# Six and six: stack transfers shared by two queues, and rows of x copied four batches at a time

## Chip, cores and metric

The kernel runs on one core of a Trainium2 chip. A core has a matrix engine (TensorE, PE in the profile), a vector engine (VectorE, DVE), a scalar engine (ScalarE, ACT), a general engine (GpSimd, POOL) and SyncE (SP), which here does nothing but issue transfers. Each engine works through its own instructions in order and waits on semaphores. SyncE and ScalarE each have a queue of transfers of their own; in the profile the issues on them stand as SPq and ACTq. The metric is the device time of one execution in microseconds, lower is better.

## What is computed

The input x has 16 batches of 128 x 256. A self-attention with 8 heads of 16 channels, whose mask is cond, is followed by a mixture of 8 experts of which each row takes the best one, and the result is added to x.

```python
q = transpose(x) @ Wq.T                       # per batch: 256 positions x 128 channels
scores = einsum('bhqd,bhkd->bhqk', qh, qh) / sqrt(16)
logits = (scores * cmask + (1 - cmask) * -1e30) * rmask
h = transpose((softmax(logits) @ qh) @ Wo.T)  # batch x 128 x 256
expert, weight = best of softmax over the top two of h @ router_w.T
out = x + weight * (silu(h @ gate_w.T) * (h @ up_w.T)) @ down_w.T
```

## The kernel before

**Attention.** The loop runs over steps s, one batch enters per step, and each engine has its own copy of the loop with the work of several batches woven into the eight heads of a step. q is masked and split by GpSimd into three bf16 parts (make_parts, line 267) so that products of parts give scores of float precision. A batch's stack (lines 381 to 385) holds for each head 96 rows: six slots of 16 channels, each slot one of the three parts, for a left side (side 0) and a right side (side 1). Filling it takes twelve transfers of 64 KB, parts to stack, each with 16 on the semaphore stack_in; line 384 issues them. There are five stacks in a ring and four sets of parts; need_parts (line 387) waits for the parts and for the stack to be free.

TensorE multiplies each stack twice. scores_for_max (line 520), at step s for batch s, feeds a maximum on VectorE (line 831). scores_for_exp (line 532) runs two steps later, with the maxima as further rows of the stack, and feeds the exponential on ScalarE (line 710). Then come the products with the values (line 544), their turning (line 554), the context (line 565) and the output projection (line 573), which stands last in a step. Line 516 waits for all twelve transfers of the batch.

**Who issues what.** SyncE, in step s (lines 458 to 470): the loads of x and cond for batch s + 5, the stack transfers of batch s + 2 (stack_parts: six of side 0 and two of side 1), the mask row of the stack (line 415), the finished row of batch s - 5 to DRAM (write_row, line 426, which waits for its gate), the copy of x of batch s - 2 beside it (write_x, line 429, from DRAM to DRAM), and one load of expert weights (line 434, 438 or 441). Batch 1 has its own lines: six transfers by each engine. Step 0 issues batch 2 from line 451.

ScalarE, in step s, runs for each head h first the exponential of batch s - 2 (from step 2 on), then at h = 0, 2, 4 and 6 one of the other four transfers of batch s + 2. Its further work in a step: copy_hidden at h = 0, copy_products (line 717) at h = 1, copy_q (line 695) of batch s + 3 at h = 2, write_max (line 738, the transfer of the maxima) at h = 3, exp_gap and copy_v at h = 5, copy_context (line 723) at h = 6. copy_q leads on to make_parts on GpSimd, write_max to scores_for_exp of the next step, copy_context to the output projection.

**Routing and experts.** After the attention the tokens are ranked by expert, a table of indices is made, and GpSimd gathers 23 tiles of 128 rows from rows_dram (line 363) and scatters the results (line 359). Before the first gather GpSimd waits for all rows (h_out), all copies of x (x_out) and the table (take_made), lines 347 to 350.

Of the kernel before, what the change touches and what calls it, by code (L numbers as in the profile page):

```python
# [15 lines left out]
P = 128  # L16
# [24 lines left out]
def adaln_ffn(nc, x, cond, wqT, woT, routerT, guT, dnT, out):  # L41
    B, D, T = x.shape
# [13 lines left out]
    XROW = HL + 1  # L56
    ROW = XROW + T
# [5 lines left out]
    with ctx:  # L63
# [3 lines left out]
        def sem(name):  # L67
            return ctx.enter_context(nc.semaphore(name))
# [7 lines left out]
        rows_dram = nc.dram_tensor("rows_dram", [TOK, ROW], F32, kind="Internal").ap()  # L76
# [94 lines left out]
        x_out = sem("x_out")  # L171
# [66 lines left out]
        def there(b):  # L238
            return 0 <= b < B
# [12 lines left out]
        def _(pool):  # L252
# [93 lines left out]

            for k in range(3):
                pool.wait_ge(h_out[k], 16 * len(range(k, B, 3)))
            pool.wait_ge(x_out, 16 * B)
            pool.wait_ge(take_made, 1)  # L350
            out_rows = out.rearrange("b d t -> (b d) t")

# [16 lines left out]
        def load_x(eng, b):  # L369
            if b >= NX:  # L370
                eng.wait_ge(q_done, b - NX + 1)
            eng.dma_start(x_sb[:, b % NX, :], x[b]).then_inc(x_in[b % NX], 16)  # L372

        def load_cond(eng, b):
            if b == NCOND:
                eng.wait_ge(first_masked, 1)
            elif b > NCOND:
                eng.wait_ge(qm_made, b - NCOND)
            eng.dma_start(cond_all[:, b % NCOND, :], cond[b:b + 1, :].to_broadcast([P, T])).then_inc(cond_all_in[b % NCOND], 16)  # L379

        def stack_part(eng, b, side, slot):

            part = (LEFT, RIGHT)[side][slot]
            eng.dma_start(stack[b % NSTACK][slot:ROWS:6, side, :, :],  # L384
                          parts[:, b % NPARTS, part, :]).then_inc(stack_in[b % NSTACK], 16)

        def need_parts(eng, b):
            if b == 0:
                eng.wait_ge(first_parts, 2)
            else:  # L390
                eng.wait_ge(parts_made, 2 * b)
            if b >= NSTACK:
                eng.wait_ge(s2_done, NH * (b - NSTACK + 1))

        def stack_first(eng, side):

            eng.wait_ge(first_hi, 1)
            for slot in range(6):
                if (LEFT, RIGHT)[side][slot] == 0:
                    stack_part(eng, 0, side, slot)  # L400
            for part in (1, 2):
                eng.wait_ge(first_parts, part)
                for slot in range(6):
                    if (LEFT, RIGHT)[side][slot] == part:
                        stack_part(eng, 0, side, slot)

        @block.sync
        def _(sp):
            def read_mask(b):
                k = b % NSTACK  # L410
                if b == 0:
                    sp.wait_ge(mask_made, 2)
                if b < NSTACK:
                    sp.wait_ge(rows_made, b + 1)
                sp.dma_start(stack[k][ROW_MASK:ROW_MASK + 1, :, :, :], mask2[b:b + 1, :, :, :]).then_inc(mask_in[k], 16)  # L415

            def stack_parts(b):
                need_parts(sp, b)
                for slot in range(6):
                    stack_part(sp, b, 0, slot)  # L420
                for slot in range(2):
                    stack_part(sp, b, 1, slot)

            def write_row(b):
                sp.wait_ge(gate_made, b + 1)
                sp.dma_start(rows_dram[b * P:(b + 1) * P, 0:XROW], h_sb[:, b % 3, :]).then_inc(h_out[b % 3], 16)  # L426

            def write_x(b):
                sp.dma_start(rows_dram[b * P:(b + 1) * P, XROW:ROW], x[b]).then_inc(x_out, 16)  # L429

            def load_experts(i):
                if i < 8:
                    k, e = i // 4, i % 4 * 2
                    sp.dma_start(gu_sb[:, k, e:e + 2, :],  # L434
                                 guT[e:e + 2, k * P:(k + 1) * P, :].rearrange("e p i -> p e i")).then_inc(experts_in, 16)
                elif i < 12:
                    e = (i - 8) * 2
                    sp.dma_start(dn_sb[:, e:e + 2, :], dnT[e:e + 2, 0:P, :].rearrange("e i t -> i e t")).then_inc(experts_in, 16)
                else:
                    e = (i - 12) * 4  # L440
                    sp.dma_start(dn2_sb[:, e:e + 4, :], dnT[e:e + 4, P:I, :].rearrange("e i t -> i e t")).then_inc(experts_in, 16)

            for b in range(4):
                load_x(sp, b)
            stack_first(sp, 0)
            load_x(sp, 4)
            load_cond(sp, 4)
            need_parts(sp, 1)
            for slot in range(6):
                stack_part(sp, 1, 0, slot)  # L450
            stack_parts(2)
            for b in range(3):
                read_mask(b)
            sp.dma_start(wo_sb[:, :], woT).then_inc(wo_in, 16)
            sp.dma_start(turn_rt[:, 0, P:CX], routerT[0:P, :]).then_inc(router_in, 16)
            sp.dma_start(turn_rt[:, 1, 0:E], routerT[P:2 * P, :]).then_inc(router_in, 16)

            for s in range(STEPS):
                if there(s + 5):
                    load_x(sp, s + 5)  # L460
                    load_cond(sp, s + 5)
                if s >= 1 and there(s + 2):
                    stack_parts(s + 2)
                    read_mask(s + 2)
                if there(s - 5):
                    write_row(s - 5)
                if there(s - 2):
                    write_x(s - 2)
                if 0 <= s - 2 < N_EXPERT_DMAS:
                    load_experts(s - 2)  # L470
            write_row(B - 1)
# [212 lines left out]
        def _(act):  # L684
            a = nc.scalar

            def copy_q(b):
                act.wait_ge(q_done, b + 1)
                if b == 0:
                    act.wait_ge(first_masked, 1)  # L690
                if b > NQ:
                    act.wait_ge(qm_made, b - NQ)
                if b >= NQ:
                    act.wait_ge(v_done, b - NQ + 1)
                a.copy(q_sb[:, b % NQ, :], q_home(b)[:, 0:T]).then_inc(q_copied, 1)  # L695
# [10 lines left out]
            def exponential(b, h):  # L706
                act.wait_ge(s2_done, NH * b + h + 1)
                if h % HG == 0 and b > 0:
                    act.wait_ge(pv_done, NG * (b - 1) + h // HG + 1)
                a.activation(probs[:, h, :, :].rearrange("p k t -> p (k t)"), bank[2 + h % 2][:, 0:NT * T], ACT.Exp,  # L710
                             scale=float(DK) ** -0.5).then_inc(exp_done, 1)

            def copy_products(b):
                act.wait_ge(pv_done, NG * (b + 1))
                if b > 0:
                    act.wait_ge(pvT_done, b)
                a.copy(pv_sb[:, :, :].rearrange("p g t -> p (g t)"), bank[PV][:, :]).then_inc(pv_copied, 1)
# [7 lines left out]
            def copy_hidden(b):  # L725
                act.wait_ge(h_done, b + 1)
                if b >= 3:
                    act.wait_ge(h_out[b % 3], 16 * (b // 3))
                a.copy(h_sb[:, b % 3, 0:HL], bank[POST][:, 0:HL]).then_inc(h_copied, 1)
# [28 lines left out]
            for s in range(STEPS):  # L758
                for h in range(NH):
                    if there(s - 2):  # L760
                        exponential(s - 2, h)
                    if h % 2 == 0 and there(s + 2):
                        if h == 0:
                            need_parts(act, s + 2)
                        stack_part(act, s + 2, 1, 2 + h // 2)
                    if h == 0 and there(s - 4):
                        copy_hidden(s - 4)
                    if h == 1 and there(s - 3):
                        copy_products(s - 3)
                    if h == 2 and there(s + 3):  # L770
                        copy_q(s + 3)
                    if h == 3 and there(s - 1):
                        write_max(s - 1)
                    if h == 5 and there(s - 4):
                        exp_gap(s - 4)
                    if h == 5 and there(s):
                        copy_v(s)
                    if h == 6 and there(s - 3):
                        copy_context(s - 3)
# [224 lines left out]
```

## Time and profile before

| | us |
|---|---|
| median of 3 runs | 264.11 (263.59 to 264.68) |
| the profiled execution | 265.08 |
| its span, first to last instruction | 263.3 |

| engine | busy us | share of the span |
|---|---|---|
| TensorE | 223.3 | 85% |
| VectorE | 142.9 | 54% |
| ScalarE | 134.4 | 51% |
| GpSimd | 114.8 | 44% |

Issuing a transfer does not count as busy, so SyncE is not in the table: its queue has to be read from the timeline. TensorE's busy time is modelled for pipelined products. The attention takes the first 172 us, routing about 14, the experts the rest. The busy share is a mean over these stages.

### The profile page before, as it was taken

The page shows a single profiled execution, that of the slowest core. Times are in us where ns is not written, and L with a number is a line of the kernel's source. Part 1 is how long each engine was busy: PE and PEld are TensorE (multiplying, and loading weights), DVE is VectorE, ACT ScalarE, POOL GpSimd, SP SyncE. Part 2 cuts the span into 40 slices and gives each one's busy share as a digit, 9 for nine tenths or more (in the row PEclk, how much of TensorE's full clock was granted, in tenths as well). Part 3 has the DMA queues.
Part 4 walks back from the last instruction along what each step waited for, and adds up shares of the span by engine and source line. Part 5 has one row for each costly group of instructions (what it writes and reads, how often), then busy time and mean ns, then how long its engine had stood idle before and what let it go on. Part 6 is the DMA issues. An engine that isn't in the chain of part 4 may idle for free.

```text
span 263.3 us, 5356 instructions
## 1 busy us (share of the span) xinstructions
PE 223.3 (85%) x1697; PEld 144.6 (55%) x1697; DVE 142.9 (54%) x364; ACT 134.4 (51%) x321; POOL 114.8 (44%) x213
## 2 busy tenths in 40 slices
PE   6999889899788988799989999601899999989970
PEld 5988466566464666367556654301565565645530
DVE  3778657787684886678778832283032332222320
ACT  2421758687674776577767888320243333333410
POOL 4847544753350552353310010055737575757341
PEclk9999999999997999989999999955699999999995
DMA  5783757486566567475644531001724434344100
GB/s 161 175 196 97 190 127 192 118 200 172 135 199 189 140 191 204 115 199 164 173 119 130 174 93 43 33 30 46 204 98 134 132 109 117 115 112 120 57 18 0
DMA packets 44923, 34.38 MB, mean 131 GB/s; under 512 B 5900, under 2 KB 42911, under 8 KB 44896
## 3 DMA queue, kind: packets, MB, share of 16 engines
q1 hardware_dynamic: 31120, 20.61, 29.2%
q0 software_dynamic: 2944, 8.24, 10.7%
q10 hardware_dynamic: 10832, 5.20, 7.7%
q8 instruction: 14, 0.23, 0.4%
q14 instruction: 13, 0.11, 0.1%
HBM read 16.91 MB, written 7.28 MB: 92 GB/s over the span
## 4 chain that ended last, share of the span: by engine, by line
SPq 45%; PE 35%; issue 7%; DMA 5%; POOL 3%; DVE 2%; ACT 1%; another core or an unknown queue 1%; ACTq 0%; POOLq 0%; DVEq 0%
SPq L384 29%; PE bank L646 11%; PE bank L666 5%; PE bank L544 3%; SPq L415 3%; PE bank L664 3%; PE bank L637 3%; SPq L379 3%; SPq L372 3%; PE bank L532 2%; SPq L429 2%; SPq L434 2%; PE bank L520 2%; DMA stack<-parts 2%; SPq L426 2%
## 5 line engine op out<-in xcount | busy, mean ns | idle before, releaser
L831 DVE TENSOR_REDUCE row_max<-bank 128x2 f32<-128x512 f32 x128 | 85.0, 687 | 34.0 <-PE bank L520 33.7
L710 ACT ACTIVATE probs<-bank 128x512 f32<-128x512 f32 x128 | 76.1, 599 | 34.0 <-PE bank L532 31.5
L520 PE MATMUL bank<-stack 96*128 96x256 bf16 x256 | 50.2, 278 | 12.0 <-DMA stack<-parts 12.0
L532 PE MATMUL bank<-stack 99*128 99x256 bf16 x256 | 49.7, 276 | 0.2
L520 PEld LDWEIGHTS bank<-stack 96*128 96x128 bf16 x256 | 20.5, 99 | 33.4 <-DMA stack<-parts 16.1
L544 PE MATMUL bank<-probs,v_sb 128*32 128x256 f32 x512 | 35.5, 396 | 0.2 <-ACT probs L710 0.2
L273 POOL TENSOR_TENSOR qm<-q_sb,cond_all 128x256 f32<-128x256 f32 x15 | 11.0, 732 | 53.7 <-ACT q_sb L695 48.1
L359 POOL DMA_INDIRECT out<-y_sb,put_i x23 | 23.2, 1007 | 24.2 <-DVE y_sb L977 18.7
L646 PE MATMUL bank<-gu_sb,gotT 128*128 x92 | 32.6, 479 | 0.0
L969 DVE SCALAR_TENSOR_TENSOR act_sb<-silu,got,bank 128x176 f32<-128x176 f32 x23 | 9.1, 398 | 40.2 <-ACT silu L795 32.3
L532 PEld LDWEIGHTS bank<-stack 99*128 99x128 bf16 x256 | 24.2, 98 | 6.9 <-ACT probs L710 2.2
L363 POOL DMA_INDIRECT got<-rows_dram,take_i x23 | 22.5, 980 | 9.2 <-issue 6.7
L789 ACT COPY gotT<-bank 128x256 f32<-128x256 f32 x23 | 8.6, 372 | 29.8 <-PE bank L637 20.6
L544 PEld LDWEIGHTS bank<-probs,v_sb 128*32 128x32 f32 x512 | 13.5, 110 | 13.2 <-issue 4.0
L646 PEld LDWEIGHTS bank<-gu_sb,gotT 128*128 128x128 f32 x92 | 16.4, 199 | 5.7 <-issue 0.8
L500 PE MATMUL bank<-ident 128*128 128x128 f32 x122 | 17.8, 288 | 1.6 <-POOL ident L257 1.6
L977 DVE TENSOR_TENSOR y_sb<-bank,got 128x256 f32<-128x256 f32 x23 | 9.8, 424 | 16.5 <-PE bank L666 7.7
L795 ACT ACTIVATE silu<-bank 128x176 f32<-128x176 f32 x23 | 7.3, 318 | 22.0 <-PE bank L646 17.1
L301 POOL TENSOR_TENSOR earlier<-earlier,onehot 128x8 bf16<-128x8 bf16 x16 | 3.2, 199 | 34.3 <-DVE onehot L867 34.3
L500 PEld LDWEIGHTS bank<-ident 128*128 128x128 f32 x122 | 16.1, 202 | 1.9 <-POOL ident L257 1.6
L637 PE MATMUL bank<-ident,got 128*128 128x128 f32 x46 | 10.7, 317 | 6.7 <-DMA got<-rows_dram,take_i 6.1
L666 PE MATMUL bank<-dn_sb,actT 48*128 x46 | 16.0, 428 | 0.0
(113 smaller groups left out, 298.9 us busy)
## 6 DMA issues: line engine op xcount, KB each, us to landing
stack<-parts SPq DMA_DIRECT2D x124, 64.0 KB, 2.5
stack<-parts ACTq DMA_DIRECT2D x68, 64.0 KB, 2.7
gu_sb<-in_guT SPq DMA_DIRECT2D x8, 352.0 KB, 4.1
rows_dram<-h_sb SPq DMA_DIRECT2D x16, 132.5 KB, 2.0
x_sb<-in_x SPq DMA_DIRECT2D x16, 128.0 KB, 3.9
rows_dram<-in_x SPq DMA_DIRECT2D x16, 128.0 KB, 2.7
cond_all<-in_cond SPq DMA_DIRECT2D x12, 128.0 KB, 4.1
dn_sb<-in_dnT SPq DMA_DIRECT2D x4, 256.0 KB, 3.6
```

What stands on the lines that cost most here:

```text
L359: g.indirect_dma_start(out_rows, bass.IndirectOffsetOnAxis(ap=put_i[:, m:m + 1], axis=0), y_sb[c][:, :], None, bounds_check=TOK - 1, oob_i ...
L363: g.indirect_dma_start(got[c][:, :], None, rows_dram[:, :], bass.IndirectOffsetOnAxis(ap=take_i[:, n:n + 1], axis=0)).then_inc(got_in[c], 16)
L384: eng.dma_start(stack[b % NSTACK][slot:ROWS:6, side, :, :], parts[:, b % NPARTS, part, :]).then_inc(stack_in[b % NSTACK], 16)
L500: t_.matmul(bank[3][:, 0:P], ident[:, :], ident[:, :], start=True, stop=True)
L520: mm = t_.matmul(bank[h % 2][:, q * T:(q + 1) * T], stack[k][0:ROWS, 0, h, q * P:(q + 1) * P], stack[k][0:ROWS, 1, h, :], start=True, stop ...
L532: mm = t_.matmul(bank[2 + h % 2][:, q * T:(q + 1) * T], stack[k][0:ROWS2, 0, h, q * P:(q + 1) * P], stack[k][0:ROWS2, 1, h, :], start=True ...
L544: mm = t_.matmul(bank[PV][c * VC:(c + 1) * VC, g * T:(g + 1) * T], v_sb[:, b % NV, k, HG * g + c, :], probs[:, HG * g + c, k, :], start=(k ...
L637: mm = t_.transpose(bank[0][:, k * P:(k + 1) * P], got[c][:, at:at + P], ident[:, :])
L646: mm = t_.matmul(bank[1 + m2][:, 0:I2], gotT[:, m2, k, :], gu_sb[:, k, bass.ds(e, 1), :].rearrange("p a i -> p (a i)"), start=(k == 0), st ...
L666: t_.matmul(bank[4 + m2][:, 0:T], actT[0:IR, m2, 1, :], dn2_sb[:, bass.ds(e, 1), :].rearrange("p a t -> p (a t)"), start=False, stop=True) ...
L710: a.activation(probs[:, h, :, :].rearrange("p k t -> p (k t)"), bank[2 + h % 2][:, 0:NT * T], ACT.Exp, scale=float(DK) ** -0.5).then_inc(e ...
L831: v.tensor_reduce(row_max[:, b % 2, :, h:h + 1], bank[h % 2][:, 0:NT * T].rearrange("p (q k) -> p q k", q=NT), AX.X, ALU.max).then_inc(max ...
```

## The change

SyncE issues the six transfers of side 0 for batches 2 to 15, ScalarE the six of side 1, at heads 0 to 5 of the step. The copies of x to rows_dram are made by one transfer for four batches, in SyncE's steps 3, 7, 11 and 15, in place of one transfer per step from step 2 to step 17. GpSimd's wait counts four of them.

```diff
@@ gpsimd
-            pool.wait_ge(x_out, 16 * B)
+            pool.wait_ge(x_out, 16 * len(range(0, B, 4)))
@@ sync
                 need_parts(sp, b)
                 for slot in range(6):
                     stack_part(sp, b, 0, slot)
-                for slot in range(2):
-                    stack_part(sp, b, 1, slot)
             def write_x(b):
-                sp.dma_start(rows_dram[b * P:(b + 1) * P, XROW:ROW], x[b]).then_inc(x_out, 16)
+
+                sp.dma_start(rows_dram[b * P:(b + 4) * P, XROW:ROW], x[b:b + 4].rearrange("b d t -> (b d) t")).then_inc(x_out, 16)
                 if there(s - 5):
                     write_row(s - 5)
-                if there(s - 2):
-                    write_x(s - 2)
+                if s % 4 == 3 and there(s - 3):
+                    write_x(s - 3)
@@ scalar
                     if there(s - 2):
                         exponential(s - 2, h)
-                    if h % 2 == 0 and there(s + 2):
+                    if h < 6 and there(s + 2):
                         if h == 0:
                             need_parts(act, s + 2)
-                        stack_part(act, s + 2, 1, 2 + h // 2)
+                        stack_part(act, s + 2, 1, h)
```

## Rows read from the trace of the kernel before

**Rows 1.** The page's chain of work that ended last, share of the span by line.
```profile
SPq L384 29%; PE bank L646 11%; PE bank L666 5%; PE bank L544 3%; SPq L415 3%; PE bank L664 3%; PE bank L637 3%; SPq L379 3%; SPq L372 3%; PE bank L532 2%; SPq L429 2%; SPq L434 2%; PE bank L520 2%; DMA stack<-parts 2%; SPq L426 2%
```
**Rows 2.** SyncE's timeline, one step: start us, us, engine, line, operation, count.
```profile
71.03 0.47 SPq L372 DMA_DIRECT2D x_sb<-in_x  x1
...
72.09 6.49 SPq L384 DMA_DIRECT2D stack<-parts  x8
...
79.26 0.58 SPq L426 DMA_DIRECT2D rows_dram<-h_sb  x1
...
81.10 0.47 SPq L372 DMA_DIRECT2D x_sb<-in_x  x1
```
**Rows 3.** Who waited for whom: us in total, times, longest us.
```profile
PE bank L520 <- DMA stack<-parts: 12.0, 11, 2.1
```
**Rows 4.** TensorE's timeline; brackets: idle before, and what ended it.
```profile
33.99 0.39 PE L520 MATMUL bank<-stack 96*128 96x256 bf16 x2 [2.12 <-DMA stack<-parts]
...
42.17 0.38 PE L520 MATMUL bank<-stack 96*128 96x256 bf16 x2
...
49.88 0.61 PE L573 MATMUL bank<-cx_sb,wo_sb 128*128 128x264 f32 x2
...
136.61 0.39 PE L520 MATMUL bank<-stack 96*128 96x256 bf16 x2 [0.70 <-DMA stack<-parts]
...
143.81 0.61 PE L573 MATMUL bank<-cx_sb,wo_sb 128*128 128x264 f32 x2
...
144.72 0.39 PE L520 MATMUL bank<-stack 96*128 96x256 bf16 x2 [0.31 <-DMA stack<-parts]
```
**Rows 5.** Stretches: us, busy by engine, granted clock (PEclk), DMA share, GB/s.
```profile
60.20:69.90 9.70, 8.33 (x80) 5.51 (x80) 7.04 (x17) 6.56 (x14) 4.12 (x11) 1.00 0.62 162
80.00:90.00 10.00, 9.97 (x83) 6.24 (x84) 7.08 (x17) 6.61 (x14) 3.44 (x7) 0.83 0.63 171
```
**Rows 6.** Lines 384 and 429, min/median/max: issue in ns, landing in us.
```profile
L384 SPq DMA_DIRECT2D stack<-parts x124: 557/600/1980, 5.9 to 142.7; - x124
L384 ACTq DMA_DIRECT2D stack<-parts x68: 553/573/1807, 5.9 to 134.0; - x68
...
DMA to landing us min/median/max: 2.0/2.6/4.4
...
L429 SPq DMA_DIRECT2D rows_dram<-in_x x16: 496/531/676, 41.0 to 157.9; - x16
...
DMA to landing us min/median/max: 2.4/2.7/3.9
```
**Rows 7.** ScalarE's timeline of one step, from head 0's exponential on.
```profile
42.80 0.60 ACT L710 ACTIVATE probs<-bank 128x512 f32<-128x512 f32 x1 [0.29 <-PE bank L532]
...
45.63 0.37 ACT L695 COPY q_sb<-bank 128x256 f32<-128x256 f32 x1 [0.24 <-PE bank L485]
...
46.08 0.67 ACTq L738 DMA_DIRECT2D stack<-max_rows  x1
46.95 0.60 ACT L710 ACTIVATE probs<-bank 128x512 f32<-128x512 f32 x1 [0.28 <-PE bank L532]
...
47.61 0.60 ACT L710 ACTIVATE probs<-bank 128x512 f32<-128x512 f32 x1
48.10 0.20 ACT L733 ACTIVATE gap_e<-gap 128x1 f32<-128x1 f32 x1
...
48.53 0.60 ACT L710 ACTIVATE probs<-bank 128x512 f32<-128x512 f32 x1
...
49.22 0.38 ACT L723 COPY cx_sb<-bank 128x264 f32<-128x264 f32 x1
50.08 0.60 ACT L710 ACTIVATE probs<-bank 128x512 f32<-128x512 f32 x1 [0.48 <-PE bank L532]
```
**Rows 8.** ScalarE's timeline in steps 0 and 1, before the exponentials begin.
```profile
12.80 3.77 ACTq L384 DMA_DIRECT2D stack<-parts  x4
...
21.89 1.20 ACTq L738 DMA_DIRECT2D stack<-max_rows  x1
```

## The prediction

> **What bounds the kernel now.** I read the chain of waits first, because it says which engine's work ends last. One line of SyncE's queue, L384, the issue of a stack transfer, holds 29% of it, and the largest line of TensorE 11% [rows 1]. Then the timeline of SyncE's queue: a step of the batch loop is one closed row of issues. From one load of x to the next it takes 81.10 - 71.03 = 10.07 us, and eight stack transfers take 6.49 us of it, 0.81 us each, one of them with a stall; the median is 0.60 us [rows 2, 6]. Last, the timeline of TensorE: line 520, the first product of a batch, stands idle until stack transfers land. The waits add this up to 12.0 us in 11 places [rows 3, 4].
>
> What TensorE would need without that wait can be read in the same view. The step of batch 3 begins at 33.99 and that of batch 4 at 42.17 with no wait between: 8.18 us. Its output projection (L573) starts 7.71 us after the step does. Where no project_q is left it starts at 143.81 - 136.61 = 7.20 us, so a late step needs 8.18 - 0.51 = 7.67 us [rows 4]. Batch 15 begins only at 144.72. From 33.99 the ten steps of batches 3 to 12 and the two after them need 10 x 8.18 + 2 x 7.67 = 97.1 us and took 110.7 us. The 13.6 us between are what the change can win in this stretch. Part of them is clock: in two stretches, of which one stands, the granted clock fell to a mean of 0.83, that is 1.2 GHz for a part of the time, after TensorE had been idle for the stack; a quiet stretch shows 1.00, 2.4 GHz [rows 5].
>
> **The change part by part.** Two stack transfers per batch leave SyncE (batches 2 to 15), and three of four copies of x. Per step that is 2 x 0.60 to 2 x 0.81 us of stack issues and 3/4 x 0.53 = 0.40 us of x issues [rows 2, 6]. SyncE's step falls from 10.07 to between 8.05 and 8.47 us; where loads are over (from batch 13's transfers on) two issues of some 0.5 us fall away as well.
>
> A copy of x over 512 rows is not in the trace. Its issue is bounded by one row's price, 0.53 us, and four times that, 2.1 us [rows 6]. Issues of very different sizes (64 KB stack, 128 KB x) cost 0.60 and 0.53 us, so size hardly counts and I take 0.53. At 2.1 us SyncE's step grows by 0.4 us, to 8.9 at most. Its landing lies between 2.7 us and 4 x 2.7 = 10.8 us. Nobody waits for it before the gathers, where GpSimd waits for the index table anyway. What queues behind it is the expert load and the next step's stack transfers. SyncE is ahead by then: by the sums below batch 3's parts land at 31.6, three steps of 8.05, less the 0.58 of the row write that the early steps don't have yet [rows 2], put batch 6's at 54.0, and TensorE wants them at 33.4 + 3 x 8.42 = 58.7. A lead of 4.7 us, which grows, covers it, and I take nothing for it.
>
> ScalarE gets two more issues per step, at heads 0 to 5 instead of 0, 2, 4 and 6. An issue runs beside the exponential ahead of it. With an issue behind it, the next ScalarE instruction starts 0.66 us after an exponential (46.95 to 47.61), without one 0.49 us after (47.61 to 48.10) [rows 7]. So an issue that has a cover costs 0.17 us. At head 1 that is hidden: the copy of q two heads on waits 0.24 us for TensorE [rows 7]. At head 3 there is no cover for two issues: write_max (46.08, 0.67 us) already fills the time of that exponential. The new issue (0.57) goes ahead of it; write_max then ends at 46.08 + 0.57 + 0.67 = 47.32, and with a tenth for the handovers head 4's exponential starts at 47.44 in place of 46.95, 0.49 us late. Head 5's new issue adds 0.17, so head 6 starts at 49.20 instead of 48.53. There the issue falls away, and the context copy comes 0.49 us behind it, at 49.69 instead of 49.22, and ends at 50.07. The output projection waits for this copy; it started at 49.88 and now starts at about 50.12 [rows 4, 7]. Behind it on TensorE's queue stands the first product of the next batch. So each full step is **0.24 us** longer, 8.42 us. Bounds: nothing if ScalarE catches up, 0.5 us if all of head 4's delay goes through (head 6's second product needs that exponential, which ends at 48.04). Steps without project_q have 0.5 us less cover; there I take 0.3 us for batch 13, whose step still holds issues, 7.97, and 7.67 for batch 14. The delayed write_max lands before the next step; gap and value copies, 0.67 us late, have most of a step until they are needed.
>
> In steps 0 and 1 ScalarE's issues have no cover. Four took 3.77 us from 12.80 on, 0.94 each [rows 8]. In step 0 one more issue stands ahead of the copy of q for batch 3 and delays it by 0.94; GpSimd makes parts of that copy before it splits the first maxima, so TensorE's turn_max(0) is late by as much. In step 1 two more issues (0.6 each) stand ahead of write_max(0), which moves from 21.89 to about 24 [rows 8] and lands some 1 to 2 us after TensorE wants it in step 2. Batch 3's step could start at 33.99 - 2.12 = 31.87 as far as TensorE is concerned [rows 4]; with 1.5 us for this (bounds 0 and 2.5) it starts at **33.4**. SyncE allows that: four stack issues fewer by then, 4 x 0.60 = 2.4 us, put batch 3's landing at 31.6.
>
> **Sum.** Batch 15 begins at 33.4 + 10 x 8.42 + 7.97 + 7.67 = 133.2 instead of 144.72, **11.5 us** earlier. What follows, 118.6 us of last steps, routing and experts, stays: no stack transfer is issued in it, and its four single copies of x are not in its chain. The profiled execution took 265.08 us around a span of 263.3, so 253.6 us around 251.8. The median of the runs shown is 264.11, 0.97 below it, so the forecast is **252.6 us**. It counts on a quiet clock, as the waits for stacks that stood ahead of both drops should be gone from the loop.
>
> The Trainium skill speaks against spreading issues ("DMA: Bandwidth & Descriptors", section "Issuing engines are not separate DMA queues"): transfers of all issuers share the same 16 engines, and spreading them only saves the sequencer's issue time, usually small beside the transfer. The trace here shows the opposite proportion: issues take SyncE's whole step while the transfers keep the DMA engines 0.62 to 0.63 busy [rows 2, 5]. By the rule's ordinary case the time would stay at 264; it is the second rival below.
>
> **Rivals.**
> (a) ScalarE's delay is hidden and the start is early: 10 x 8.18 + 2 x 7.67 from 31.9 gives batch 15 at 129.0, so 15.7 us less, 248.4; with the late start 249.9. For it: each ScalarE step has waits of 0.29, 0.24, 0.28 and 0.48 us [rows 7]. Against it: the delay arises behind the first three and ends in a copy that TensorE waits for.
> (b) The transfers bound the loop, not the issues: nothing is won, 264. For it: the engines are the same and the bytes too. Against it: a share of 0.62 in a step of 9.70 us becomes 0.62 x 9.70 / 8.42 = 0.71 [rows 5].
> (c) SyncE stays the bound, or the stack behind a joined copy lands late: SyncE's step at 8.9 us gives 33.4 + 89 + 7.97 + 7.9 = 138.3, so 6.4 us less, 257.7. A landing 10.8 - 2.7 = 8.1 us later at the copy of step 3 eats the lead of 4.7 us and costs 3.4 us, the next one less: 256 to 258. The Trainium skill has a rule for this ("DMA: Bandwidth & Descriptors", "Queues, rings and completion order"): a completion increment lands only behind all earlier writes of its DMA engine, in every queue, so ScalarE's half would wait too. In the trace stacks land within 2.0 to 4.4 us with single copies among them [rows 6]; no run yet shows a large one.
> (d) Slower: ScalarE becomes the bound. It needs 8.18 less its four waits, 6.89 us a step [rows 4, 7], and 0.17 (head 1) + 0.77 (head 3, counted without head 4's wait) + 0.17 (head 5) - 0.17 (head 6) more after the change, 7.83. If an issue takes d instead of 0.57 us, six add 6 x (d - 0.57), now uncovered. At the 0.94 of steps 0 and 1 [rows 8] that is 10.05 us a step, batch 15 at about 151, **270.5**. It turns slower from d = 0.84, where eleven such steps of 9.47 use up the gain. Against it: the median on ScalarE's queue is 0.573 us over 68 issues [rows 6], with SyncE issuing without a pause beside it.
>
> **How the numbers follow.** Chances: the forecast (250.5 to 255.5) 0.60, (a) 0.15, (c) 0.14, (b) 0.05, (d) 0.06. The range leaves out (b), (d) and the far tip of (a): 248.5 to 258. Its ends also hold the bounds of the unknown costs: 0.5 us per step in place of 0.24 gives 255.2, and two clock drops of at most 10.00 - 8.18 = 1.8 us each [rows 4, 5] 256.2. A difference of 0.5% is about what a measurement of this kernel can tell from no change. Faster by more than that: 0.90; within: 0.04 (most of b); slower: 0.06.
>
> **What would show it.** SyncE's queue has idle time within the loop for the first time, and L384 on its queue drops out of the head of the chain, with TensorE's lines in its place. L520 no longer waits for stack transfers from batch 4 on. L573 waits for the context copy (L723) by 0.2 to 0.3 us in most steps. Steps of TensorE are 8.2 to 8.7 us apart, with no granted clock under 1.00 in the loop. ScalarE's issues stay at 0.55 to 0.6 us. Waits of L520 for stacks behind steps 3, 7 or 11 would speak for (c); steps above 9 us with ScalarE busy throughout, for (d).

## The result and the profile after

The changed kernel takes 257.25 us (median of 10 runs, 256.04 to 262.34) where the kernel before took 264.66 on the same chip: a ratio of 0.9728, 95% interval 0.9686 to 0.977. The forecast was 252.6 us with a range of 248.5 to 258.0. The time lies in the range, 4.65 us above the forecast, and 2.7% below the kernel before where 4.4% were forecast. The profiled execution took 256.64 us around a span of 254.9. From line 520 on, the code of the changed kernel stands one line lower than before, so L519 is scores_for_max, L531 scores_for_exp, L572 the output projection, L722 copy_context and L737 write_max.

The page's chain of work that ended last, by engine and by line, in the changed kernel:

```profile
PE 65%; SPq 9%; DMA 6%; issue 4%; ACT 4%; DVE 3%; POOL 3%; ACTq 2%; another core or an unknown queue 1%; POOLq 0%; DVEq 0%
PE bank L645 11%; PE bank L543 11%; PE bank L531 9%; PE bank L519 9%; SPq L384 6%; PE bank L665 5%; PE bank L572 4%; PE bank L663 3%; PE bank L636 3%; ACT probs L709 3%; PE bank L484 2%; PE bank L564 2%; PE bank L553 2%; DMA stack<-max_rows 2%; DMA cond_all<-in_cond 2%
```

L384 on SyncE's queue has fallen from 29% [rows 1] to 6%, and TensorE's own lines of the loop (L543, L531, L519) stand in its place. Who waited for whom (us in total, times, longest us) says the same, and names waits of TensorE that the loop did not have before; PEld is its load of weights for a product:

```profile
PEld bank L572 <- ACT cx_sb L722: 4.7, 11, 1.1
...
PE bank L572 <- ACT cx_sb L722: 1.7, 3, 0.8
...
PE bank L519 <- DMA stack<-parts: 1.0, 2, 0.7
...
PE bank L531 <- DMA stack<-max_rows: 0.3, 1, 0.3
```

In the kernel before, the first of these lines had a single wait, of the last batch, behind the loop's full steps:

```profile
PEld bank L573 <- ACT cx_sb L723: 0.7, 1, 0.7
```

The 12.0 us of waiting for stacks [rows 3] are down to 1.0; in their place TensorE waits for ScalarE's context copy in most steps and once for the maxima. From 93 us on SyncE itself waits for a free stack, 6.9 us in four places. SyncE's timeline (start us, us, engine, line, operation, count), with one step without and one with a joined copy of x:

```profile
62.28 0.50 SPq L372 DMA_DIRECT2D x_sb<-in_x  x1
62.82 0.48 SPq L379 DMA_DIRECT2D cond_all<-in_cond  x1
63.40 4.07 SPq L384 DMA_DIRECT2D stack<-parts  x6
...
69.26 0.57 SPq L372 DMA_DIRECT2D x_sb<-in_x  x1
...
76.46 0.56 SPq L428 DMA_DIRECT2D rows_dram<-in_x  x1
77.06 0.62 SPq L433 DMA_DIRECT2D gu_sb<-in_guT  x1
77.72 0.47 SPq L372 DMA_DIRECT2D x_sb<-in_x  x1
```

The steps take 6.98 and 8.46 us; over the eight from 31.72 to 92.10 the mean is 7.55, while the eight of the kernel before from 33.22 to 110.53 had a mean of 9.66. The joined copy's issue took 0.56 us here. Its line and that of the stacks (issue min/median/max in ns; landing in us):

```profile
L384 SPq DMA_DIRECT2D stack<-parts x96: 552/604/1773, 6.1 to 122.7; - x96
L384 ACTq DMA_DIRECT2D stack<-parts x96: 553/574/1452, 6.1 to 125.2; - x96
...
DMA to landing us min/median/max: 2.0/2.9/5.7
...
L428 SPq DMA_DIRECT2D rows_dram<-in_x x4: 538/550/1148, 45.6 to 136.4; - x4
...
DMA to landing us min/median/max: 4.7/5.2/5.8
```

TensorE's timeline, with the starts of steps that the argument needs, two output projections (L572) and a late second product (L531):

```profile
33.59 0.39 PE L519 MATMUL bank<-stack 96*128 96x256 bf16 x2 [0.27 <-DMA stack<-parts]
...
41.44 0.71 PE L572 MATMUL bank<-cx_sb,wo_sb 128*128 128x264 f32 x2
41.99 0.38 PE L519 MATMUL bank<-stack 96*128 96x256 bf16 x2
...
76.46 0.71 PE L572 MATMUL bank<-cx_sb,wo_sb 128*128 128x264 f32 x2 [0.84 <-ACT cx_sb L722]
...
86.26 0.39 PE L531 MATMUL bank<-stack 99*128 99x256 bf16 x2 [0.35 <-DMA stack<-max_rows]
...
135.64 0.38 PE L519 MATMUL bank<-stack 96*128 96x256 bf16 x2
```

An undisturbed step is 41.99 - 33.59 = 8.40 us long, against 8.18 before. The ten steps of batches 3 to 12 have 86.17 us between 33.59 and 119.76, a mean of 8.62, and two of them take 8.92 and 9.27. ScalarE's timeline of the undisturbed step, and of the end of the longest:

```profile
37.50 0.60 ACT L709 ACTIVATE probs<-bank 128x512 f32<-128x512 f32 x1
37.51 0.56 ACTq L384 DMA_DIRECT2D stack<-parts  x1
38.11 0.68 ACTq L737 DMA_DIRECT2D stack<-max_rows  x1
38.90 0.60 ACT L709 ACTIVATE probs<-bank 128x512 f32<-128x512 f32 x1 [0.80 <-PE bank L531]
...
41.00 0.39 ACT L722 COPY cx_sb<-bank 128x264 f32<-128x264 f32 x1
...
73.98 1.15 ACTq L384 DMA_DIRECT2D stack<-parts  x1
75.18 0.20 ACT L732 ACTIVATE gap_e<-gap 128x1 f32<-128x1 f32 x1 [0.93 <-issue]
...
76.03 0.38 ACT L722 COPY cx_sb<-bank 128x264 f32<-128x264 f32 x1
```

At head 3 the exponential covers the new issue, and write_max stands behind it uncovered: head 4's exponential starts 1.40 us after head 3's. At 73.98 one issue took 1.15 us instead of 0.57, and the chain through the context copy to L572 carries it on: that step is the one of 9.27 us. The last view is that of stretches, by TensorE's steps (us, busy by engine, granted clock, DMA share, GB/s):

```profile
41.99:50.70 8.71, 8.56 (x81) 5.51 (x80) 6.99 (x18) 6.53 (x15) 4.60 (x10) 1.00 0.74 206
50.70:59.34 8.64, 8.60 (x81) 5.44 (x80) 7.12 (x18) 6.54 (x15) 4.46 (x11) 1.00 1.03 244
...
77.01:85.53 8.52, 8.43 (x82) 5.51 (x81) 7.04 (x17) 6.45 (x14) 3.49 (x8) 1.00 0.94 230
```

The granted clock stays at 1.00, the 2.4 GHz level, in all of them: the drops to 0.83 [rows 5] are gone with the waits ahead of them. The DMA share rises to about 0.9 to 1.0 in the two steps that follow the joined copies of 45.56 and 76.46.

### The profile page after: what moved, and what is told of

It reads as the page before. It is cut to its first block, busy times and chain, and to the rows that moved or that the text cites. A ratio compares the mean times of both kernels' runs of the same rounds, so it can differ in the third digit from the quotient of the medians.

```text
span 254.9 us, 5344 instructions
## 1 busy us (share of the span) xinstructions
PE 222.9 (87%) x1697; PEld 143.5 (56%) x1697; DVE 143.2 (56%) x364; ACT 132.9 (52%) x321; POOL 114.7 (45%) x213
## 4 chain that ended last, share of the span: by engine, by line
PE 65%; SPq 9%; DMA 6%; issue 4%; ACT 4%; DVE 3%; POOL 3%; ACTq 2%; another core or an unknown queue 1%; POOLq 0%; DVEq 0%
PE bank L645 11%; PE bank L543 11%; PE bank L531 9%; PE bank L519 9%; SPq L384 6%; PE bank L665 5%; PE bank L572 4%; PE bank L663 3%; PE bank L636 3%; ACT probs L709 3%; PE bank L484 2%; PE bank L564 2%; PE bank L553 2%; DMA stack<-max_rows 2%; DMA cond_all<-in_cond 2%
## 5 line engine op out<-in xcount | busy, mean ns | idle before, releaser
L519 PE MATMUL bank<-stack 96*128 96x256 bf16 x256 | 49.5, 274 | 1.2 <-DMA stack<-parts 1.0
L531 PE MATMUL bank<-stack 99*128 99x256 bf16 x256 | 49.0, 273 | 1.2 <-ACT probs L709 0.5
L543 PE MATMUL bank<-probs,v_sb 128*32 128x256 f32 x512 | 34.3, 385 | 0.2 <-ACT probs L709 0.2
L645 PE MATMUL bank<-gu_sb,gotT 128*128 x92 | 33.3, 487 | 0.0
L519 PEld LDWEIGHTS bank<-stack 96*128 96x128 bf16 x256 | 20.9, 98 | 19.3 <-DVE row_max L830 10.5
L531 PEld LDWEIGHTS bank<-stack 99*128 99x128 bf16 x256 | 22.9, 97 | 9.3 <-ACT probs L709 3.3
L543 PEld LDWEIGHTS bank<-probs,v_sb 128*32 128x32 f32 x512 | 13.4, 109 | 12.7 <-issue 6.1
```

The source lines that it names most:

```text
L519: mm = t_.matmul(bank[h % 2][:, q * T:(q + 1) * T], stack[k][0:ROWS, 0, h, q * P:(q + 1) * P], stack[k][0:ROWS, 1, h, :], start=True, stop ...
L531: mm = t_.matmul(bank[2 + h % 2][:, q * T:(q + 1) * T], stack[k][0:ROWS2, 0, h, q * P:(q + 1) * P], stack[k][0:ROWS2, 1, h, :], start=True ...
L543: mm = t_.matmul(bank[PV][c * VC:(c + 1) * VC, g * T:(g + 1) * T], v_sb[:, b % NV, k, HG * g + c, :], probs[:, HG * g + c, k, :], start=(k ...
L645: mm = t_.matmul(bank[1 + m2][:, 0:I2], gotT[:, m2, k, :], gu_sb[:, k, bass.ds(e, 1), :].rearrange("p a i -> p (a i)"), start=(k == 0), st ...
```

## The experiments

All twelve ran in three groups, each on one chip beside the kernel before. Its median was 262.93 us in the first group (split alone, joined copies alone, head 3 left out, joined copies late), 265.99 in the second (maxima first, batch 2 split, four single copies, four and eight) and 266.91 in the third (the three repeats, seven and five). Ratios are compared, since the times differ between groups. One thing behind the loop blurs them: in five profiles (skips head 3 again, seven and five, batch 2 split, four single copies, four and eight) the granted clock falls once more, to 0.50, the 1.2 GHz level, for 3.4 to 6.8 us in the expert stage, and what follows the start of batch 15 takes 121.2 to 122.7 us, against 118.6 to 119.9 in the nine others. In four and eight TensorE had been busy for 4.89 of the 7.10 us ahead of that drop. The question was which part of the change gains, why both together don't gain what the sums of the forecast gave, and what holds the loop now.

| kernel | SyncE, ScalarE | x copies | ratio to before, 95% interval |
|---|---|---|---|
| changed kernel | 6, 6 | joined | 0.9728, 0.9686 to 0.977 |
| changed, again | 6, 6 | joined | 0.9712, 0.9655 to 0.9769 |
| split alone | 6, 6 | single | 0.9717, 0.967 to 0.9764 |
| joined copies alone | 8, 4 | joined | 0.9747, 0.971 to 0.9785 |
| joined copies alone, again | 8, 4 | joined | 0.9741, 0.9688 to 0.9793 |
| ScalarE skips head 3 | 6, 6 | joined | 0.9591, 0.9548 to 0.9633 |
| skips head 3, again | 6, 6 | joined | 0.9519, 0.9459 to 0.958 |
| seven and five, no head 3 | 7, 5 | joined | 0.9512, 0.9448 to 0.9576 |
| joined copies late | 6, 6 | joined | 0.9696, 0.9649 to 0.9744 |
| write_max first at head 3 | 6, 6 | joined | 0.9769, 0.9715 to 0.9823 |
| joined, batch 2 split | 8, 4 | joined | 0.9838, 0.9775 to 0.9902 |
| four single copies in a row | 8, 4 | single | 1.0008, 0.9949 to 1.0067 |
| four and eight | 4, 8 | joined | 0.9881, 0.9808 to 0.9954 |

**The split alone** (before, with the six and six, copies of x singly in every step):

```diff
-                for slot in range(2):
-                    stack_part(sp, b, 1, slot)
...
-                    if h % 2 == 0 and there(s + 2):
+                    if h < 6 and there(s + 2):
...
-                        stack_part(act, s + 2, 1, 2 + h // 2)
+                        stack_part(act, s + 2, 1, h)
```

> Six and six, x copied singly as before. Theory 1 (ScalarE's order at head 3 costs a fixed 0.22 us per step, and the joined copies of x, by loading the DMA engines, hold up write_max's landing and some issues for about 2 us in all): SyncE's step of about 7.5 us grows by 0.4 and stays under TensorE's, the bursts are gone, so 255 to 257.5, no slower than the changed kernel at 257.2. Rival 2 (SyncE's issues still set the step): 0.43 us more in each of ten steps, 260 to 262.

It took 255.85 us, ratio 0.9717: the whole gain of the change. SyncE's step had a mean of 8.08 us and TensorE's undisturbed step was 8.38 to 8.44, with the same waits for the context copy:

```profile
73.50 1.25 ACTq L384 DMA_DIRECT2D stack<-parts  x1
74.80 0.20 ACT L731 ACTIVATE gap_e<-gap 128x1 f32<-128x1 f32 x1 [1.03 <-issue]
```

Again one long issue on ScalarE, and again the step that holds it is long (9.38 us). With the split, SyncE has room even with single copies.

**The joined copies alone** (before, with the joined copies):

```diff
-                if there(s - 2):
-                    write_x(s - 2)
+                if s % 4 == 3 and there(s - 3):
+                    write_x(s - 3)
```

> Eight and four as before, only the copies of x joined. SyncE's step falls from 10.07 by 0.40 us and remains the bound, so both theories expect about ten times 0.4 us less than before, 260 to 261.5. If the joined copies by themselves hold up what is queued behind them, 262 to 265.

It took 256.43 us, ratio 0.9747, so more was won than expected. SyncE's step fell from 9.66 to 8.60 us, not by the 0.40 that the forecast had for the copies. Worked out over the eight steps from 33.21 to 101.98: the copies themselves cost 0.18 us a step in place of 0.57, a difference of 0.39, as forecast. The three issues around them (expert load, load of x, load of cond) cost 1.50 in place of 1.84, and the eight stacks 5.44 in place of 5.90. The same kernel ran once more in the third group:

> Eight and four as before, joined copies alone, once more. SyncE's step had a mean of 8.60 us against TensorE's 8.16, so SyncE still ends last by a little: 0.972 to 0.985, and the one of the four whose ratio moves most between chips. If the first 0.975 was SyncE no longer bounding at all, 0.970 to 0.976.

The ratio was 0.9741. SyncE's step was 8.96 us this time; the copies had 0.14 and the issues around them 1.45, so that part repeats, while the stacks had 6.04 and gained nothing. The 0.34 and 0.39 us in the neighbours are mostly not the copies' doing: two issues of 1.82 and 1.50 us in the kernel before (at 61.24 and 90.72) hold about 0.30 of them, issues as long stand elsewhere on the queue in every run, and in the other versions with joined copies the three neighbours take anything from 1.46 to 1.89 us. What repeats is the price of the copies' own issues, about 0.4 us a step. The chain of this run:

```profile
SPq 39%; PE 36%; issue 6%; DMA 5%; DVE 3%; POOL 3%; another core or an unknown queue 2%; ACT 2%; ACTq 0%; POOLq 0%; DVEq 0%
SPq L384 29%; PE bank L647 11%; PE bank L667 4%; PE bank L545 4%; PE bank L533 3%; PE bank L638 3%; PE bank L665 3%; SPq L415 3%; DMA stack<-parts 2%; PE bank L521 2%; SPq L372 2%; SPq L379 2%; DMA cond_all<-in_cond 2%; SPq L435 1%
```

and its waits for stacks:

```profile
PE bank L521 <- DMA stack<-parts: 8.9, 11, 1.8
```

L384 on SyncE's queue still holds 29% here, as before the change, and TensorE waits for stacks in 11 places. In the profile of the first run it is the other way round: L384 holds 9% of the chain, TensorE's lines 71%, and the waits are two:

```profile
PE bank L521 <- DMA stack<-parts: 4.0, 2, 2.9
```

So joined copies alone bring SyncE so near to TensorE's pace that either can be the one that ends last. TensorE's own step is 8.16 to 8.17 us in the first of the two runs, the length it has with nothing in its way.

**Head 3 left out** (changed kernel, ScalarE's six behind heads 0, 1, 2, 4, 5 and 7):

```diff
-                    if h < 6 and there(s + 2):
+                    if h in HEADS and there(s + 2):          # (0, 1, 2, 4, 5, 7)
...
-                        stack_part(act, s + 2, 1, h)
+                        stack_part(act, s + 2, 1, HEADS.index(h))
```

> The changed kernel, but ScalarE issues its six at heads 0, 1, 2, 4, 5 and 7, so that write_max has no stack issue ahead of it at head 3 and the copy of the context is not delayed. Theory 1: steps without disturbance fall from 8.40 to 8.18 us and the output projection returns to 7.72 us after the step's start; write_max goes out 0.6 us earlier, so its late landings shrink too: 2.5 to 4.5 us less than the changed kernel, 253 to 255. Rival 3 (the remaining time is DMA load, not ScalarE's order): within 1 us of the changed kernel.

It took 251.97 us, ratio 0.9591. TensorE's undisturbed step is back to the length it has before the change, and L572 stands 7.72 us behind the start of its step; one such step:

```profile
82.08 0.38 PE L519 MATMUL bank<-stack 96*128 96x256 bf16 x2
...
89.80 0.61 PE L572 MATMUL bank<-cx_sb,wo_sb 128*128 128x264 f32 x2
90.24 0.38 PE L519 MATMUL bank<-stack 96*128 96x256 bf16 x2
```

90.24 - 82.08 = 8.16 us, against 8.40 in the changed kernel, with nothing else moved. Batch 15 begins at 130.06 instead of 135.64. The interval lies clear of that of the changed kernel. Both ran again side by side in the third group:

> The changed kernel once more, beside the joined copies alone, the version that skips head 3 and a seven/five split, all on one chip. If the two parts don't add because TensorE and ScalarE, not SyncE, set the loop: 0.971 to 0.976 of the kernel before, as at first. If its gain hangs on SyncE's pace, which differed between chips in the runs so far: 0.976 to 0.985.

> Six and six, joined copies, ScalarE's stacks behind heads 0, 1, 2, 4, 5 and 7, once more. If what ScalarE's head-3 order costs TensorE is the difference (0.3 to 0.5 us per step in ten steps), 0.956 to 0.963, so 1.0 to 1.6 per cent below the changed kernel on this chip too. If the first result was chance: within 0.5 per cent of the changed kernel.

These gave 0.9712 and 0.9519, 258.82 and 254.74 us: skipping head 3 is worth 1.4% by the first pair of ratios and 2.0% by the second. In the profile of the second, batch 15 begins at 132.07; of its ten full steps most take 8.16 to 8.21, and one 9.45 because the maxima came late and held up scores_for_exp by 1.1 us. The two profiled runs of this pair take the same time, 255.82 and 255.56 us: batch 15 begins 2.32 us earlier without head 3 (132.07 against 134.39), and the drop of the clock in the expert stage uses that up. So these two profiles show 2.3 us in the loop and not the whole 2.0%. In the first pair the profiled runs differ by 5.6 us, all of it ahead of batch 15.

**Joined copies late** (changed kernel, the four copies in SyncE's steps 15 to 18):

```diff
+                if 15 <= s < 19:
+                    write_x(4 * (s - 15))
...
-                if s % 4 == 3 and there(s - 3):
-                    write_x(s - 3)
```

> The changed kernel, but the four joined copies of x are issued in SyncE's steps 15 to 18, behind the last stack transfer. Theory 1: without their load write_max lands in time, undisturbed steps of 8.40 us throughout: 1 to 2 us less than the changed kernel, 255 to 256.3. Rival 3, if the load were the main remainder: 3 us or more less. If load has no part: no difference, since SyncE has time to spare.

It took 256.07 us, ratio 0.9696, whose interval overlaps that of the changed kernel. No wait of scores_for_exp for the maxima is left; the long steps that remain (9.12, 8.80, 8.76) wait for the context copy, the first behind an issue of 1.32 us. So the late maxima are not the main part; by the two ratios they are worth about 0.3%, which the intervals don't tell from nothing.

**Maxima first** (changed kernel, write_max ahead of the stack issue at head 3):

```diff
+                    if h == 3 and there(s - 1):
+                        write_max(s - 1)
                     if h < 6 and there(s + 2):
...
-                    if h == 3 and there(s - 1):
-                        write_max(s - 1)
```

> The changed kernel, but at head 3 ScalarE issues write_max ahead of the stack transfer. The two together still outlast the exponential, so if the wait of the output projection for the context copy is the fixed price, undisturbed steps stay at 8.40 us; write_max goes out 0.6 us earlier, so the two steps that began late with it (0.21 and 0.51 us) are repaired: 0.5 to 1 us less than the changed kernel's ratio of 0.973, that is 0.969 to 0.972. If the late maxima were the whole matter, as with head 3 left out: 0.959.

It took 258.91 us, ratio 0.9769: no better, though no wait for the maxima is left in its profile. The undisturbed steps are still 8.41 to 8.49 us, and L572 still waits for the copy. What costs TensorE the 0.2 us is that two issues follow one exponential, in either order, and not which of the two goes first.

**Joined copies, batch 2 split** (joined copies alone; batch 2 issued six and six in step 0; ScalarE's side of the edit is left out here):

```diff
-                for slot in range(2):
+                for slot in range(2 if b > 2 else 0):
```

> Copies of x joined, eight and four, except that batch 2 is split six and six. If joining alone takes SyncE's queue off the path and what the split is still good for is the start (batch 3's step began at 35.76 with joining alone, 32.2 with the split that leaves out head 3, both with steps of 8.16 us), then batch 3 begins 1.3 to 3 us earlier than with joining alone and the time is 253 to 255 where joining alone had 256.4. If the whole loop needs the split: 256 to 257.

It took 261.68 us, ratio 0.9838, a clear miss. Batch 3's step began at 34.73, and even that only after a wait of 2.23 us for its stack. SyncE's step was 8.90 us, so TensorE waited for stacks for 8.8 us in 8 places and batch 15 began at 137.58. The earlier start that it was meant to give did not come (34.16 and 34.51 with joined copies alone), and its interval overlaps theirs. Some 3 us of its profiled time lie behind the start of batch 15 (122.7 us against 119.6 and 119.9), where the clock drops once more.

**Four single copies in a row** (before, with the copies of steps 3, 7, 11 and 15 as four transfers each):

```diff
-                if there(s - 2):
-                    write_x(s - 2)
+                if s % 4 == 3 and there(s - 3):
+                    for b in range(s - 3, s + 1):
+                        write_x(b)
```

> Eight and four, and in steps 3, 7, 11 and 15 four single copies of x in a row in place of the joined one: same bytes at the same places, as many issues as before. Joining cut SyncE's step from 9.66 to 8.60 us, of which 0.43 is the price of the missing issues. If the other 0.64 comes from where the copies stand (nothing in three of four steps to queue behind), steps average 9.0 us and the time is 258 to 260.5; if it comes from the number of transfers, steps of 9.6 us and 262 to 264; if the issues themselves are nearly free, 256 to 257.

It took 266.28 us, ratio 1.0008: nothing is left of the gain, as expected if the number of transfers is what counts. In its profiled run (266.39 us) batch 15 begins at 142.58, still 2.1 us earlier than before, and what follows is 3.5 us longer. SyncE's timeline of two copy steps:

```profile
48.53 2.62 SPq L429 DMA_DIRECT2D rows_dram<-in_x  x4
...
86.17 4.14 SPq L429 DMA_DIRECT2D rows_dram<-in_x  x4
```

Four issues take 2.62 and 4.14 us, the second time with one of 2.27 among them, so about 0.6 to 0.7 each without it; one joined one takes 0.55. The number of transfers is what costs, and gathering them into one step only moves that cost: TensorE waited 3.86 us for the stack behind the second.

**Four and eight** (changed kernel, two transfers of side 0 moved to ScalarE, heads 6 and 7):

```diff
-                for slot in range(6):
+                for slot in range(4):
...
-                    if h < 6 and there(s + 2):
+                    if there(s + 2):
...
-                        stack_part(act, s + 2, 1, h)
+                        stack_part(act, s + 2, 1 if h < 6 else 0, h if h < 6 else h - 2)
```

> The changed kernel, but SyncE issues four and ScalarE eight, one at every head. Theory 1: head 6's issue stands ahead of the context copy and adds 0.17 us, head 7's lies in a wait: steps of 8.57 us, and more issues that can meet a long one, 257 to 259.5. Rival (d), ScalarE as the bound with issues uncovered at 0.57 us each: steps of 9.5 us or more, 265 and up.

It took 261.3 us, ratio 0.9881. Undisturbed steps stay at 8.38 to 8.40, so ScalarE isn't the bound, but late maxima (2.3 us in 3 places) and long issues (up to 1.70 us) lengthen four steps to 8.91, 8.87, 8.97 and 9.15. In the profiles that is little: batch 15 begins at 136.02, 0.4 us later than in the changed kernel, and the other 2.9 us between the two lie behind it, at the drop of the clock. So the ratio is a loss, but how much of it is ScalarE's work isn't shown; it is far less than rival (d) would have.

**Seven and five** (joined copies, SyncE seven stacks, ScalarE five behind heads 0, 1, 2, 4 and 7):

```diff
                 for slot in range(6):
                     stack_part(sp, b, 0, slot)
+                stack_part(sp, b, 1, 0)
...
-                    if h < 6 and there(s + 2):
+                    if h in HEADS and there(s + 2):          # (0, 1, 2, 4, 7)
...
-                        stack_part(act, s + 2, 1, h)
+                        stack_part(act, s + 2, 1, 1 + HEADS.index(h))
```

> Joined copies, SyncE seven stacks, ScalarE five (behind heads 0, 1, 2, 4 and 7). SyncE's step should be about 8.0 to 8.2 us (one issue of 0.60 to 0.81 over the six and six one, one less than eight and four at 8.60), TensorE's 8.16. If SyncE has just enough room: within 0.5 per cent of the version that skips head 3, or a little faster for one long ScalarE issue less. If SyncE's long issues tip it over: 0.5 to 1.5 per cent slower than that, with the wait for the stacks back in several steps.

It took 254.76 us, ratio 0.9512, the same as skipping head 3 beside it (0.9519). SyncE's step was 8.31 us, by this close to TensorE's; one stack came late enough to be waited for within the loop (0.89 us), and batch 15 began at 132.21. Both are some 2% faster than the changed kernel of this group (0.9519 and 0.9512 over 0.9712).

## Why the prediction came out as it did

**Right: what bounded the kernel, and what the change takes away.** Nearly all of the wait for stacks is gone, SyncE's queue leaves the head of the chain, the clock stays at 1.00, and SyncE has idle time within the loop for the first time. The split alone shows that two issues fewer on SyncE are enough for it.

**The start: the sum right, its terms only in part.** Batch 3's step begins at 33.59 (forecast 33.4). The forecast put most of the delay on write_max(0); it was issued at 23.49, near the forecast 24, but TensorE did not wait for it. What TensorE waited for was turn_max (0.57 and 0.54 us in steps 1 and 2) and an exponential (0.45 us), together about the 1.5 us. And batch 3's last transfer landed at 33.5 and not at 31.6, which cost another 0.27. That the sum came out within 0.2 us is partly luck; in the repeat the step begins at 32.70.

**Right: the price at head 3.** The forecast was 0.24 us a step through head 4's exponential, the context copy and the output projection. The undisturbed step is 8.40 instead of 8.18, so 0.22; the context copy starts 7.41 us into the step (41.00 - 33.59), against 49.22 - 42.17 = 7.05 before [rows 4, 7], so 0.36 later where 0.47 was forecast, and L572 at 7.85 instead of 7.71. Skipping head 3 removes exactly this.

**Wrong: ScalarE's remaining cost, taken as nothing.** Ten steps at 8.40 would be 84.0 us, as forecast at 8.42; they took 86.17. Nearly all of the 2.2 us missing are in five steps. The steps of 8.71 and 9.27 us hold issues on ScalarE's queue of 0.82 and 1.15 us instead of 0.57, at heads 3 and 5, and are 0.31 and 0.87 longer than 8.40. Those of 8.64, 8.92 and 8.52 us add 0.9, and two of them have the second product late because the maxima came late: the sentence that "the delayed write_max lands before the next step" failed there. So did the sign that "ScalarE's issues stay at 0.55 to 0.6 us". Long issues stood in the kernel before as well, on SyncE's queue [rows 6], where they were part of a step that was late anyway; from 26 us on none of ScalarE's was above 0.85 us there. With six on ScalarE, four in the changed kernel's profile are 0.97 to 1.15 us long and five in the split alone's 0.97 to 1.43. Where in the step such an issue falls decides: one of 1.09 us at 60.69, near head 1, left its step at 8.40, while those at heads 3 and 5 went through to the output projection as the rows above show. What such issues coincide with stands in the last section.

Late maxima appear in versions where joined copies run inside the loop and ScalarE issues six or eight: 0.3 and 0.5 us in the two profiles of the changed kernel, 1.1 in the second of skipping head 3, 2.3 in four and eight, where 1.4 of it stands at 27.34, ahead of the first joined copy, so that a joined copy is not the only thing that makes them late. None appears in the kernel before, in the split alone, in the joined copies alone or when the joined copies come late; nor is there one in the first profile of skipping head 3 and in maxima first, so they are not in every run that could have them. The Trainium skill ("DMA: Bandwidth & Descriptors", section "Queues, rings and completion order") has the rule by which this could happen, that a completion follows the earlier writes of its DMA engine in every queue; a DMA share of 0.94 to 1.03 behind the two copies shown agrees with it. The maxima that came late at 86.26 had been issued at 81.52 and landed in the order of issue, between two stack transfers of SyncE's queue, 4 us after the copy itself had landed (82.24). No run separates the rule from plain contention.

**Wrong: the size of SyncE's step.** The term 3/4 x 0.53 = 0.40 us holds for the copies' own issues (0.39 and 0.43 measured). Alone they took 1.06 and 0.70 us off SyncE's step. Of the rest, 0.37 and 0.07 us are what issues above 0.85 us took less (counted over 0.60), and 0.2 to 0.3 us a step stay unexplained. It did not show in the time here, since SyncE is off the path with either value. Two estimates of SyncE's step, 8.05 and 8.47 us, were also too high, because the one step of 10.07 us they start from holds a long issue (1.70 us at 75.59) and is above the mean of eight, 9.66; measured is 7.55.

**The bounds.** A joined copy's issue was bounded by 0.53 and 2.1 us and took 0.55; its landing was bounded by 2.7 and 10.8 us and took 5.2. So rival (c), a stack late behind a joined copy, did not come true: the wait for stacks is 1.0 us, 0.7 of it ahead of the loop's full steps and 0.27 at the start of batch 3's, and in the ten steps behind that there is none. Rival (b), the transfers as the bound, fell with the result. The Trainium skill's sentence ("DMA: Bandwidth & Descriptors", "Issuing engines are not separate DMA queues") says that spreading issues saves only the sequencer's time; that is what the split alone saved, and here it was worth 2.8%. Rival (d) fell with four and eight: even two more issues on ScalarE left the undisturbed step at 8.39. Rival (a) is not the changed kernel, but what the version that skips head 3 comes to: its batch 15 begins at 130.06, and (a) had 129.0 with the early and 130.5 with the late start.

**Where the difference is.** Of the 3.1 us between the forecast's span (251.8) and that of the profiled run (254.9), the start has 0.2, the ten steps 2.0, batches 13 and 14 0.2, and what follows batch 15 has 0.7 (119.3 instead of 118.6). The median of the result lies another 0.6 above its own profiled run, where before it lay 0.97 below.

**Why the parts don't add.** The split alone gives 0.9717, the joined copies alone 0.9747, both 0.9728. The split already takes SyncE out of the path and pays at ScalarE; the joined copies then shorten a queue that has room. Alone, they leave ScalarE untouched (steps of 8.16) and SyncE only just behind (8.60 to 8.96). The two ways end at nearly the same time for different reasons, and what gains is both without the price at head 3, 0.9591 and 0.9519. Whether that needs the joined copies isn't shown: no run leaves head 3 out with single copies, and SyncE's 8.08 us in the split alone is already below TensorE's 8.16.

## What to carry to other kernels

When transfers are moved from a full queue to a compute engine, look at each place where two issues would follow one instruction: the first is covered, the second isn't, and it costs as much as the path from there to the next shared engine lets through. Cost a queue's step by the mean of several, not by one, and by its median issues with the long ones counted apart: a long issue that falls on a line once or twice looks like a property of that line. Two parts of a change that relieve the same queue are worth running alone: once the first has taken that queue off the path, the second adds nothing.

## What the runs showed of the hardware

A transfer of 512 rows (512 KB) costs the issuing queue 0.55 us, as one of 128 rows does (0.53), while four single ones in a row cost 2.62, and 4.14 with one long issue among them. Issues well above 0.85 us turn up at nearly the same moment on both queues; here are SyncE's and ScalarE's, in the split alone (start us, us), the two 0.28 us apart:

```profile
59.93 1.22 SPq L424 DMA_DIRECT2D rows_dram<-h_sb  x1
```

```profile
60.21 0.97 ACTq L384 DMA_DIRECT2D stack<-parts  x1
```

They come back some 13 us apart on ScalarE in that profile (60.21, 73.50, 86.52 and 99.53 us), which is no multiple of a step of 8.4. They keep time with another queue, which the page of the profile calls instruction; its line in the changed kernel (packets, MB, share of the 16 engines):

```profile
q8 instruction: 14, 0.23, 0.4%
```

In the split alone packets of 16 KB on this queue begin at 59.68, 73.19, 85.92, 99.38 and 125.09 us and take 0.93 to 1.61 us, and each of ScalarE's five long issues overlaps one. Over all fourteen profiles, 140 of the 144 issues above 0.95 us between 26 and 150 us overlap such a packet, and the other four one of 8 KB on the second queue of that name; of the 3031 issues up to 0.85 us, 7% overlap a 16 KB packet. So the long issues come with the loading of instructions. That the loading makes them long is the likely reading, but no run changes it.
